# Tail sums ahead of a scan loop, a constant lead of five slots, W_x split on GpSimd and ScalarE, and an earlier send of B and C

**Profiler page.** The page is one execution under the profiler, slowest core; times in us unless marked ns, Lnnn a source line. Parts: engine busy times, 40 slices in busy tenths (PEclk is TensorE's granted clock), DMA queues, the critical chain, the costliest instruction groups (busy, mean ns, idle before and its releaser), DMA issues.

```text
span 295.0 us, 4761 instructions; the slowest of 8 cores (292.7 to 295.0 us)
## 1 busy us (share of the span) xinstructions
PE 264.6 (90%) x1630; PEld 185.4 (63%) x1630; DVE 245.9 (83%) x288; ACT 180.2 (61%) x374; POOL 206.0 (70%) x184
## 2 busy tenths in 40 slices
PE   6778998998687889999999699879999889999994
PEld 2366785445454466666766367556555679999992
DVE  3599878347897879999999999989988899998822
ACT  4484857976788277667868668749515344544421
POOL 2394956424955635999999898995615499999740
PEclk9999999869799799999999779999999999999998
DMA  6974321299900000000000000021126427434001
GB/s 88 295 188 126 87 86 42 61 197 291 365 7 0 0 2 0 3 0 1 2 0 2 0 1 3 2 80 63 32 55 174 137 79 215 126 103 120 30 0 71
DMA packets 12579, 23.12 MB, mean 78 GB/s; under 512 B 2666, under 2 KB 4122, under 8 KB 12428
## 3 DMA queue, kind: packets, MB, share of 16 engines
q1 hardware_dynamic: 12556, 22.83, 27.6%
HBM read 21.86 MB, written 0.96 MB: 77 GB/s over the span
## 4 chain that ended last, share of the span: by engine, by line
PE 62%; DVE 15%; ACT 12%; issue 6%; DMA 2%; POOL 1%; SPq 1%; DVEq 0%; ACTq 0%
PE bank L749 15%; PE bank L712 10%; PE bank L51 7%; PE bank L52 6%; PE bank L53 6%; PE bank L759 4%; PE bank L631 4%; ACT bank L1032 3%; DVE bank L1279 3%; PE bank L726 3%; DMA x_raw<-x 2%; PE bank L781 2%; PE bank L746 2%; DVE e_hist L1267 1%; DVE wx_lo L1197 1%
## 5 line engine op out<-in xcount | busy, mean ns | idle before, releaser
L1471 POOL TENSOR_TENSOR gain<-dtu_o,bb 128x1024 f32<-128x1024 f32 x32 | 75.5, 2359 | 15.7 <-DVE bank L1279 8.8
L1279 DVE TENSOR_TENSOR_SCAN bank<-bank,gain 128x1024 f32<-128x1024 f32 x32 | 73.2, 2288 | 2.7 <-ACT bank L1032 1.6
L749 PE MATMUL bank<-prod,ident 128*128 128x256 f32 x244 | 63.4, 404 | 0.0
L749 PEld LDWEIGHTS bank<-prod,ident 128*128 128x128 f32 x244 | 46.8, 198 | 20.4 <-issue 9.7
L712 PE MATMUL bank<-a_diag,tail_dt 32*128 32x512 f32 x128 | 38.3, 706 | 8.5 <-DVE e_hist L1267 5.9
L1289 DVE TENSOR_TENSOR prod<-bank,cc 128x1024 f32<-128x1024 f32 x32 | 38.9, 1214 | 1.2
L1032 ACT ACTIVATE bank<-late_dt,a_neg 128x255 f32<-128x255 f32 x96 | 39.7, 462 | 0.0
L1267 DVE TENSOR_TENSOR e_hist<-bank,dtu_t 128x1024 f32<-128x1024 f32 x22 | 26.5, 1214 | 13.4 <-ACT bank L1019 13.4
L1019 ACT ACTIVATE bank<-bank 128x1024 f32<-128x1024 f32 x22 | 22.0, 1008 | 21.6 <-PE bank L712 21.4
L1479 POOL TENSOR_TENSOR e_hist<-e_hist,dtu_t 128x1024 f32<-128x1024 f32 x10 | 23.5, 2354 | 5.9 <-ACT e_hist L1019 5.6
L1526 POOL TENSOR_TENSOR wg_lo<-q,wg_hi 128x512 fp32r<-128x512 f32 (+1 forms) x14 | 17.3, 1250 | 10.9 <-ACT wg_hi L1125 10.7
(11 more groups left out here) (188 smaller groups left out, 571.2 us busy)
## 6 DMA issues: line engine op xcount, KB each, us to landing
wraw<-w_in SPq DMA_DIRECT2D x16, 256.0 KB, 3.8
q<-qw_gu SPq DMA_DIRECT2D x12, 256.0 KB, 4.1
bb<-bc_scratch SPq DMA_DIRECT2D x4, 512.0 KB, 9.1
cc<-bc_scratch SPq DMA_DIRECT2D x4, 512.0 KB, 13.5
wo<-w_out SPq DMA_DIRECT2D x1, 2048.0 KB, 19.5
q_late<-qw_gu SPq DMA_DIRECT2D x8, 256.0 KB, 3.2
q_late<-qw_d SPq DMA_DIRECT2D x6, 256.0 KB, 3.6
x_raw<-x SPq DMA_DIRECT2D x4, 256.0 KB, 6.8
```

The source lines that it names most:

```text
L749: last = pe.matmul(yp, ident[:, :], prod[:, s % RP, n, :], start=False, stop=(g4 == NG4 - 1 and n == count - 1))
L1279: dve.tensor_tensor_scan(state[s % 2], state[s % 2], gain[:, s % RG].rearrange("p n t -> p (n t)"), 0.0, ALU.mult, ALU.add).then_inc(h_don ...
L1471: pool.tensor_tensor(gain[:, s % RG], dtu_o[:, d % 2:d % 2 + 1, :].broadcast_to([P, 4, OWN]), bb[:, 4 * g4:4 * g4 + 4, :], ALU.mult).then_ ...
```

**Timings so far.**

| what | before |
|---|---|
| median of 3 runs (lowest to highest) | 298.34 us (298.09 to 298.67) |
| the profiled execution, its own time and span | 297.16 us, span 295.0 us |
| spans of the 8 cores | 292.7 to 295.0 us |
| busy: PE, DVE, ACT, POOL | 264.6, 245.9, 180.2, 206.0 us |
| the chain that ended last, by engine | PE 62%, DVE 15%, ACT 12%, issue 6% |
| one scan of a slot, DVE (L1279) | 2288 ns |
| one product with C or with dt u, DVE (L1289, L1267) | 1214 ns |
| one gain or one product with dt u, POOL (L1471, L1479) | 2359 and 2354 ns |
| one tail sum, DVE (L1257), in the loop | 1103 ns in the mean, 0.67 to 2.30 us |
| SP: write of B and C issued; loads of bb and cc issued from | 55.98 us; 57.50 us |

**Task.**

```python
proj = hidden_states @ W_in.T
x, gate = (proj[..., :D_IN], proj[..., D_IN:])         # D_IN = 1024, H = 512
xc = conv_b
for j in range(K):                                      # K = 4 taps
    xc = xc + conv_w[:, j] * xpad[:, j:j + L, :]
x = jax.nn.silu(xc)
ssm = x @ W_x.T
ts, Bm, Cm = (ssm[..., :R], ssm[..., R:R + N], ssm[..., R + N:])   # R = 32, N = 16; each through an RMS norm
dt = jax.nn.softplus(ts @ W_dt.T + b_dt)
A = -jnp.exp(A_log)
def step(state, inp):
    dt_t, B_t, C_t, u_t = inp
    dA = jnp.exp(dt_t[..., None] * A)
    state = state * dA + (dt_t * u_t)[..., None] * B_t[:, None, :]
    y = jnp.einsum('bdn,bn->bd', state, C_t)
    return (state, y)
# y + x * D, times silu(gate), @ W_out.T
...
w_gu = _dequant(qweight_gu, qzeros_gu, scales_gu, g_idx_gu)
gate, up = jnp.split(x2 @ w_gu, 2)
return (silu(gate) * up) @ w_d
```

**Patch.**

- All eight tail sums and history gains (dt u of the history) are made ahead of the loop, the tail sums into a buffer of their own for each tile; the gains are written in place over `dt` and `u`. Four own gains (dt u of the own tokens) are made ahead of the loop and four in the slots -1 to 2, where both kinds had been spread over the loop.
- The units run five slots ahead in the whole loop. Before it was five up to slot 4, two units in slot 5, and six after. The units of the odd slots from 1 on go to GpSimd (13 units); before it was those of the odd slots from 7 on (10 units).
- The contraction of a tile is split: its first half ahead of a slot's sum, its second half behind it, with the last unit weighted in that same slot. Carry turns, copies and gate products are put by one rule of the slot number, and the first product with W_out moves from slot 26 to slot 27.
- `wx_lo` and `wx_last` are made by GpSimd, no longer by VectorE; ScalarE copies the repeated part of `wx_hi` in one operation; the diagonals of A for tiles 1 to 7 are made after the convolution's low parts, where four had been made before them.
- The write of B and C to DRAM is issued before the wait for six earlier transfers, and no longer after it.

```diff
--- before.py
+++ after.py
@@ -136,17 +136,16 @@
     NL = 4
-    OUT_SLOTS = {GROUPS - 6: (0,), GROUPS - 5: (1,), GROUPS - 4: (2, 3), GROUPS - 3: (4,), GROUPS - 2: (5,),
-                 GROUPS - 1: (6,)}
+    OUT_SLOTS = {GROUPS - 5: (0, 1), GROUPS - 4: (2, 3), GROUPS - 3: (4,), GROUPS - 2: (5,), GROUPS - 1: (6,)}
     WARM_UP = 7
     PAIRED = range(GROUPS - NG4, GROUPS - 1)
-    CATCH_UP, BLANK_SLOT, PAD_SLOT = NG4 + 1, 18, GROUPS - 6
-    UNITS_AT = {s: (s + 5,) for s in range(CATCH_UP)} | {CATCH_UP: (CATCH_UP + 5, CATCH_UP + 6)} | {
-        s: (s + 6,) for s in range(CATCH_UP + 1, UNITS_H - 6)}
-    EARLY_EXP = CATCH_UP + 5
-    POOLED_AT = {s: s + 6 for s in range(NG4 + 3, UNITS_H - 6, 2)}
+    BLANK_SLOT, PAD_SLOT = 18, GROUPS - 6
+    LEAD_UNITS = 5
+    UNITS_AT = {s: s + LEAD_UNITS for s in range(UNITS_H - LEAD_UNITS)}
+    POOLED_AT = {s: h for s, h in UNITS_AT.items() if s % 2}
     POOLED = tuple(POOLED_AT.values())
-    LEAD_TURN, LEAD_TAIL, LEAD_GAIN, LEAD_OWN = 7, 9, 8, 6
+    LEAD_TURN, LEAD_GATE = 7, 8
+    OWN_AHEAD = 4
     SPLIT = (slice(0, HIST + 1), slice(HIST + 1, L))
@@ -212,11 +211,13 @@
         a_diag = at("a_diag", [P, DT, NS, BLK])
         e_hist = [at(f"e_hist{i}", [P, NBLK, NS, BLK]) for i in range(RE - 1)]
         d_diag = at("d_diag", [P, DT, P])
-        tail_dt, carry_t, carry = at("tail_dt", [P, 2, HIST]), at("carry_t", [P, P]), at("carry", [P, 2, NS])
+        carry_t, carry = at("carry_t", [P, P]), at("carry", [P, 2, NS])
         at = Region(nc, scan_at + 72 * KB, 52 * KB)
         gain, b_pad = at("gain", [P, RG, 4, OWN]), at("b_pad", [P, HB, NS, BLK])
+        tails_at = at.at
         yg = at("yg", [P, DT, OWN])
-        dtu_h, dtu_o = at("dtu_h", [P, 2, HIST]), at("dtu_o", [P, 2, OWN])
+        tail_dt = Region(nc, tails_at, 8 * KB)("tail_dt", [P, DT, HIST])
+        at.at += 4 * KB
         prod = at("prod", [P, RP, 4, OWN])
         late_dt = at("late_dt", [P, DT - 2, L])
@@ -368,21 +369,24 @@
             return {0: state[0], 2: state[1], 4: state[1]}.get(h, args_p)
+        def dtu_h(d):
+            return dt[d][:, 0:HIST]
+        def dtu_o(d):
+            return u[:, d, 0:HIST]
         def history_gain(engine, d):
-            engine.wait_ge(soft_done, d + WHOLE if d else FIRST)
-            if d >= 2:
-                engine.wait_ge(tdtu_made, d - 1)
-            engine.tensor_tensor(dtu_h[:, d % 2, :], dt[d][:, 0:HIST], u[:, d, 0:HIST],
-                                 ALU.mult).then_inc(dtuh_done, 1)
+            engine.wait_ge(tail_done, d + 1)
+            engine.tensor_tensor(dtu_h(d), dt[d][:, 0:HIST], u[:, d, 0:HIST], ALU.mult).then_inc(dtuh_done, 1)
         def own_gain(engine, d):
             engine.wait_ge(soft_done, d + WHOLE)
-            if d >= 2:
-                engine.wait_ge(drive_done, NG4 * (d - 1))
-            engine.tensor_tensor(dtu_o[:, d % 2, :], dt[d][:, HIST:], u[:, d, HIST:],
-                                 ALU.mult).then_inc(dtuo_done, 1)
+            engine.wait_ge(dtuh_done, d + 1)
+            engine.tensor_tensor(dtu_o(d), dt[d][:, HIST:], u[:, d, HIST:], ALU.mult).then_inc(dtuo_done, 1)
         def at_slot(s, lead, step=NG4):
@@ -500,11 +504,11 @@
                 sp.wait_ge(rows_made, HOT_ROWS)
                 sp.dma_start(hot_d, hot_r[:, :].bitcast(F32)).then_inc(quant_out, 16)
-                sp.wait_ge(quant_out, 16 * 6)
                 sp.wait_ge(ts_done, 2)
                 sp.dma_start(bc_d, ts[R:SF, HIST:]).then_inc(bc_out, 16)
                 sp.wait_ge(bc_out, 16)
+                sp.wait_ge(quant_out, 16 * 6)
                 for dst, row, done in ((bb, 0, bb_in), (cc, NS, cc_in)):
                     for i in range(NS // NL):
                         sp.dma_start(dst[:, NL * i:NL * (i + 1), :],
@@ -590,6 +594,7 @@
                     if m == DT - 1:
                         pe.wait_ge(u_done, DT)
+                        pe.wait_ge(wx_rest, 2)
                         pe.matmul(fp, wx_last[:, :], u[:, m, :], start=False, stop=True).then_inc(wx_used, 1)
                         return
                     pe.wait_ge(uhi_done, m + 1)
@@ -686,7 +691,7 @@
                     if d >= 2:
                         pe.wait_ge(carry_done, d - 1)
                     for t in range(HB):
-                        last = pe.transpose(tp_dtu[:, P * t:P * (t + 1)], dtu_h[:, d % 2, P * t:P * (t + 1)],
+                        last = pe.transpose(tp_dtu[:, P * t:P * (t + 1)], dtu_h(d)[:, P * t:P * (t + 1)],
                                             ident[:, :])
                     last.then_inc(tdtu_made, 1)
@@ -709,15 +714,15 @@
                         pe.wait_ge(weighted_done, {3: 2, 4: 3, 5: 4}.get(h, by_vector(h)))
                     for i in range(2):
                         r = slice(BLK * (2 * half + i), BLK * (2 * half + i + 1))
-                        last = pe.matmul(args_of(h)[:, 512 * i:512 * (i + 1)], tail_dt[r, d % 2, P * tb:P * (tb + 1)],
+                        last = pe.matmul(args_of(h)[:, 512 * i:512 * (i + 1)], tail_dt[r, d, P * tb:P * (tb + 1)],
                                          a_diag[r, d].rearrange("p n x -> p (n x)"), start=True, stop=True)
                     last.then_inc(args_done, 1)
                 def contract(d, tb):
                     pe.wait_ge(weighted_done, by_vector(2 * HB * d + 2 * (tb + 1)))
-                    if 2 * HB * d + 2 * tb + 1 in POOLED:
-                        pe.wait_ge(pool_weighted, POOLED.index(2 * HB * d + 2 * tb + 1) + 1)
+                    if 2 * HB * d + 2 * tb in POOLED:
+                        pe.wait_ge(pool_weighted, POOLED.index(2 * HB * d + 2 * tb) + 1)
                     pe.wait_ge(tdtu_done, min(d + 2, DT))
                     if d == 0:
                         pe.wait_ge(b_placed, PADDED)
@@ -795,33 +800,20 @@
                 gate(3)
                 arguments(5)
                 for s in range(1, GROUPS + 1):
-                    if s == CATCH_UP:
-                        arguments(EARLY_EXP)
-                        gate(LATE_GATES)
-                    for h in UNITS_AT.get(s, ()):
-                        if h != EARLY_EXP:
-                            arguments(h)
+                    if s in UNITS_AT:
+                        arguments(UNITS_AT[s])
                     for d in at_slot(s, 2):
-                        if d > 1:
-                            contract(d, 0)
-                            contract(d, 1)
+                        contract(d, 0)
+                    for d in at_slot(s, 1):
+                        turn_carry(d)
                     sum_group(s - 1)
                     for d in at_slot(s, 2):
-                        if d > 1:
-                            turn_carry(d)
-                    if s == NG4 - 1:
-                        turn_carry(1)
-                    if s == 2:
-                        turn_gain(2)
+                        contract(d, 1)
                     for d in at_slot(s, LEAD_TURN):
-                        if d >= 3:
-                            turn_gain(d)
-                    for d in at_slot(s, LEAD_GAIN):
-                        if d in GATE_TILES[1:]:
+                        turn_gain(d)
+                    for d in at_slot(s, LEAD_GATE):
+                        if d in GATE_TILES:
                             gate(d + 1)
-                    if s == NG4 - 2:
-                        contract(1, 0)
-                        contract(1, 1)
                     for d in OUT_SLOTS.get(s, ()):
                         out_product(d)
                 for j in range(2):
@@ -951,9 +943,8 @@
                     act.activation(xt_hi[:, k, :], tp[k][:, :], ACT.Copy).then_inc(hi_done, 1)
                 act.wait_ge(wx_in, 16)
                 act.activation(wx_hi[:, :, 0:SF], wxraw[:, :, :], ACT.Copy)
-                for i in range(2):
-                    copied = act.activation(wx_hi[:, :, SF + R * i:SF + R * (i + 1)], wxraw[:, :, 0:R], ACT.Copy)
-                copied.then_inc(wx_split, 1)
+                act.activation(wx_hi[:, :, SF:].rearrange("p d (i r) -> p d i r", r=R),
+                               wxraw[:, :, 0:R].unsqueeze(2).broadcast_to([P, DT, 2, R]), ACT.Copy).then_inc(wx_split, 1)
                 act.preload_act_table_set(SILU_SET)
                 act.wait_ge(conv_in, 32)
                 for m in range(DT):
@@ -1075,37 +1066,20 @@
                 for s in range(GROUPS):
                     decays_first = s in POOLED_AT
                     for d in at_slot(s, 1):
-                        if 1 < d < DT - 1:
-                            copy_carry(d)
+                        copy_carry_t(d)
                     if decays_first:
                         decays(s + 1)
-                    for h in UNITS_AT.get(s, ()):
-                        if h != EARLY_EXP:
-                            exponentials(h)
-                    if s == NG4 - 1:
-                        copy_carry_t(1)
-                        copy_carry(1)
```

(92 more changed lines are left out.)

**Outcome.** The edit saved 1.6% of the run time.

| what | after |
|---|---|
| median of 4 runs (lowest to highest) | 292.78 us (292.55 to 294.83) |
| ratio to before (before 298.21 us, median of 4) | 0.9838, 95% interval 0.9804 to 0.9872 |
| the profiled execution, its own time and span | 292.55 us, span 290.8 us |
| spans of the 8 cores | 286.3 to 290.8 us |
| busy: PE, DVE, ACT, POOL | 263.7, 239.0, 180.0, 216.6 us |

By the medians the kernel became 5.4 us faster; the ratio, which leaves out executions in which the cores of one die ran longer at a lower granted clock, says 1.6%, or 4.8 us. The forecast was 8.6 us, to 289.7 us.

What follows compares the result with a forecast made beforehand. The change acts from 14 to 215 us, the FFN behind is untouched, so time won should reach the end: 1.2 + 4.6 + 0.5 + 2.0 + 0.8 - 0.5 = 8.6; 298.3 - 8.6 = 289.7 us, between 286 and 296.

Steps and rivals of the forecast that it cites:

- The front wins 1.2 us: Before the loop: W_x off VectorE frees the convolution's taps earlier, ending TensorE waits of 1.00 and 0.20 us; gain 1.2 us.
- Slots 0 to 8 win 4.6 us: Loop start, 71.44 to 119.24 us: tail sums leave, GpSimd takes three products, slot 5's double step disappears; 4.6 us.
- five tail sums fit into 6.4 us of VectorE's idle time: Before the first weighting: five tail sums leave VectorE's loop for its idle 6.42 us; part of the 4.6 us.
- Slots 9 to 16 win 0.5 us: Middle of the loop: four slots take VectorE 16.1 us, not 17.0, but TensorE is busy about 16.6; gain 0.5 us.
- the split contraction takes 0.5 us back: Second contraction waits for its own slot's weighting, free where TensorE already lags; loss 0.5 us in all.
- The strongest case against: That contraction stalls TensorE 1.6 us in seven tiles, clock drops, GpSimd enters carries late; about 301 us; slower 0.11.
- 2.0 us come back between slots 17 and 20: From 156 to 173 us: a 2.30 us tail, tables and a 0.81 clock made four slots last 19.8 us; 2.0 back.
- The wait for the decays at slot 27 goes: 0.8 us: Late in the loop, at 197 us: the 1.03 us wait for the decays goes; gain 0.8 us.
- The earlier send of B and C: 0: Transfer of B and C: saves about 2 us of a landing that the carry hides; gain 0.

**Why the forecast had the direction and the range, and missed a stage.**

The forecast was 289.7 us within 286 to 296, mostly faster; the kernel went from 298.2 to 292.8 us. **The gain has two causes that add up within the noise.** Moving the split of W_x off VectorE gives 2.8 us: with that part alone undone the kernel took 0.9933 (0.9895 to 0.9971) of the time before, against 0.9838 (0.9804 to 0.9872). The new order of the history's units gives 2.9 us: with nothing but that order the kernel took 0.9902 (0.9864 to 0.9940). Its visible part is the slot that had to weight two units, slot 5, which went from 7.5 to 3.5 us. The two sum to 5.7 us, against 5.4 by the medians and 4.8 by the ratio. Tail sums and gains ahead of the loop, the third part, show no gain: put back into the loop, 0.9802 (0.9738 to 0.9866).

- *The front wins 1.2 us.* Right in mechanism, half the size. The convolution's taps started at 20.09 us, not 24.05 (the slowest core of each), TensorE's 1.00 us wait for them went, and the normalized features behind the projection came 2.4 us sooner on the median core. That the first scan moved by exactly the forecast 1.2 us is luck, two misses that cancel: 2.4 won, and 1.4 given back by the tail sums (next point).
- *Slots 0 to 8 win 4.6 us, and five tail sums fit into 6.4 us of VectorE's idle time.* 4.1 us measured, about as much as slot 5 alone won. Elsewhere gains and losses cancel: slots 1, 3 and 6 to 8 won 0.9, 1.2 and 1.0 us, slots 2 and 4 lost 2.4 and 0.6. In slot 5 TensorE also ran at half clock for 3.2 us on all eight cores of the kernel before, and on none of the changed one. With three GpSimd units given back to VectorE, and still one unit in slot 5, there was no such fall in it and it took 4.5 us; no run tells the fall and the second unit apart. The idle time was not wide enough for the tail sums. Six sums took 1.08 us each, not 0.68, while GpSimd made the gains beside them, and the first weighting of a unit came 10.5 us after the features on every core, where it had been 9.1 on six of eight. The Trainium skill, GPSIMD Engine Reference, section 8 (Key points), says that GpSimd shares its SBUF interfaces with VectorE, with contention for VectorE instructions that read two SBUF inputs. The trace agrees: the sum reads two inputs, and took 1.08 us beside GpSimd's products and 0.68 with GpSimd at rest.
- *Slots 9 to 16 win 0.5 us, and the split contraction takes 0.5 us back.* 0.8 us won. TensorE set the pace at 16.6 us for four slots, as forecast, and the split contraction never stalled it there. The strongest case against, 1.6 us of stall in each of seven tiles and 301 us, did not come: behind the sum of its slot the contraction waited 0.24 us at most on any core, since TensorE runs behind VectorE.
- *2.0 us come back between slots 17 and 20.* **This is the step that failed.** They took 20.5 us, 2.0 more than before, a miss of 4.0 us, more than the forecast's whole error of 3.1 us. It failed twice. First in reading: the 19.8 us and the clock of 0.81 came from the slowest core. The clock had fallen in this stretch on three cores of eight only; the median core took 18.5 us, with a 2.3 us tail sum in it but no fall to give back. Second in mechanism: the tail sum went, and a wait took its place. The change moved the first copy of the tile's carry from before ScalarE's two table loads and SiLU to behind them. TensorE then waits 2.0 us for it, the scan of slot 20 waits 2.18 us for the carry, which it did on no core before, and behind TensorE's gap the clock falls to half on seven of eight cores. Filling TensorE's gap with repeated matmuls kept the clock at 1.00 on all eight and took 1.3 us off these slots, though no measurable time off the whole (0.9821, 0.9759 to 0.9883). Moving the tables one slot earlier removed the wait for the carry (the slot went from 5.80 to 3.54 us) but held up an exponential instead.
- *The wait for the decays at slot 27 goes: 0.8 us.* It went. Slots 21 to 26 won 0.4 us. Slots 27 to 30 then lost 0.8: the first product with W_out now stands in slot 27, where TensorE is full to the end, and VectorE waits 0.76 us for the sum of tile 6. That move was in the diff, and the sum had no term for it.
- *The earlier send of B and C: 0.* The load was issued 3.05 us earlier (54.45 against 57.50 us on the slowest cores), and the first scan waited for the carry as before. No run changed this alone.

The fall of the clock is what the Trainium skill, TensorE: Matmul & The Clock Gate, Part 1, tells of: half rate is the state that an idle array goes to, and activity releases it. The trace agrees: 0.62 to 0.70 granted from 157 to 166 us behind the 2.0 us gap on seven cores, 1.00 with the gap filled. But a gap of that length is not enough by itself: before the change all eight cores idled 2.46 us in the same stretch and three fell, and the changed kernel has a 2.0 us gap on all eight cores between 83 and 91 us, behind which one fell. The same page says that the clock gate's window runs free of the kernel's own start, so that the point of a transition varies from run to run. That fits two cores of one execution (of the kernel with ScalarE's gate tables one slot earlier) that were both idle for 2.43 us, one of which kept the full clock while the other ran at half for 14 us. That the window's position is the reason was not shown by a run.

What stays open: the share of the split contraction inside the new order of the units was not measured alone, and neither was the place of the first product with W_out. GpSimd's three earlier units were: with them back on VectorE the kernel took 0.9921 of the time before, 2.5 us more than the changed one, but only 0.9 us of it in slots 0 to 8 and 1.4 us through a longer half clock in slots 17 to 20.

**What to carry to other kernels.**

Read a stage on all cores before you count on getting its time back: the slowest core is slow because something fell there that the others may not have had. When an operation that TensorE waits for moves in a list, look at what long, rarely run items (table loads, a wide activation) it now stands behind; a 2 us hole can cost its own length and a stretch at half clock on top, on some cores and not on others. And idle time on one engine is not free room while the other engine that would run beside it slows what is put there.

**What the runs showed that was not expected.**

- Kernels that differ only ahead of slot 6 differ in slots 17 to 20. With units of slots 1, 3 and 5 on VectorE that stage took 22.0 us on the median core, not 20.5, through a half clock that lasted some 10 us on five cores, not 7; on the other three it lasted 3 us, and they took 20.2 to 20.3 us.
- A better median core can be a worse kernel. With the tables in slot 17, slots 17 to 20 took 1.2 us less on the median core, and six cores ended at 286.6 to 291.6 us. The other two needed 293.8 and 293.9, and the whole took 0.9976 (0.9932 to 1.0021) of the time before.
